# Gathers behind layer 1's last low part, and one DRAM layout of 32 copies for all tiles

**Profile.** One profiled execution on the slowest core, in us unless ns is written; L12 is line 12 of the kernel. 1 busy time (PEld: TensorE's weight loads), 2 busy tenths in 40 slices (PEclk: granted clock), 3 DMA queues, 4 the chain that ended last, 5 costly groups with the idle time before them and its releaser, 6 DMA issues.

```text
span 1423.5 us, 12756 instructions
## 1 busy us (share of the span) xinstructions
PE 1285.5 (90%) x4188; PEld 787.1 (55%) x4188; DVE 1120.5 (79%) x964; ACT 676.9 (48%) x774; POOL 999.5 (70%) x612
## 2 busy tenths in 40 slices
PE   0739999999999999999999999999999999999998
PEld 0416555555555655565655565565555656556656
DVE  1538889878886988898987698988888698889882
ACT  1215554544454544555454455454544555445552
POOL 6808877767884777877776687777777677765652
PEclk9969999999999999999999999999999999999998
DMA  7978988777888588987656466667777777755310
GB/s 218 193 212 217 219 186 207 196 198 199 219 214 190 146 199 218 222 242 255 248 208 216 136 236 222 221 171 195 208 197 204 210 210 216 244 203 195 137 75 1
DMA packets 97539, 281.29 MB, mean 198 GB/s; under 512 B 13359, under 2 KB 23343, under 8 KB 78464
## 3 DMA queue, kind: packets, MB, share of 16 engines
q1 hardware_dynamic: 87232, 277.82, 68.1%
q0 software_dynamic: 10240, 2.64, 1.8%
HBM read 277.79 MB, written 38.47 MB: 222 GB/s over the span
## 4 chain that ended last, share of the span: by engine, by line
PE 28%; POOL 24%; issue 16%; DMA 14%; DVE 13%; ACT 3%; SPq 2%; ACTq 0%; DVEq 0%; POOLq 0%
POOL low L354 16%; DMA right_sb<-x0t 11%; POOL gathered L343 8%; DVE kept L536 6%; PE z_ps L414 6%; PE z_ps L406 6%; PE z_ps L428 5%; PE z_ps L415 5%; PE z_ps L385 3%; DVE low L546 2%; DVE passing_ps L536 2%; DMA x0t<-gathered 2%; ACT high L623 2%; PE spare_ps L460 1%; DVE right_sb L556 1%
## 5 line engine op out<-in xcount | busy, mean ns | idle before, releaser
L354 POOL TENSOR_TENSOR low<-kept,high 128x1024 fp32r<-128x1024 f32 x288 | 691.1, 2402 | 344.5 <-ACT high L623 311.4
L536 DVE TENSOR_TENSOR kept<-x_rows,z_ps 128x1024 f32<-128x1024 f32 x448 | 534.8, 1211 | 81.1 <-ACT z_ps L626 53.9
L623 ACT ACTIVATE high<-kept 128x1024 fp32r<-128x1024 f32 x288 | 305.1, 1059 | 303.9 <-DVE kept L536 200.3
L414 PE MATMUL z_ps<-high,w_high 128*128 128x512 f32 x960 | 420.2, 438 | 26.4 <-ACT high L623 26.2
L428 PE MATMUL z_ps<-low,w_high 128*128 128x512 f32 x960 | 363.2, 458 | 43.2 <-POOL low L354 43.2
L415 PE MATMUL z_ps<-high,w_low 128*128 128x512 f32 x960 | 390.2, 406 | 0.0
L343 POOL DMA_INDIRECT gathered<-in_table,index_sb x320 | 308.2, 963 | 63.8 <-issue 50.4
L546 DVE TENSOR_TENSOR low<-passing_ps,high 128x1024 fp32r<-128x1024 f32 x192 | 234.0, 1219 | 113.4 <-PE z_ps L428 65.6
L406 PE MATMUL z_ps<-kept,w_whole 128*128 128x512 f32 (+1 forms) x640 | 308.7, 600 | 15.1 <-DVE kept L536 15.1
L428 PEld LDWEIGHTS z_ps<-low,w_high 128*128 128x128 f32 x960 | 180.0, 195 | 174.6 <-issue 92.5
L414 PEld LDWEIGHTS z_ps<-high,w_high 128*128 128x128 f32 x960 | 188.8, 197 | 126.1 <-ACT high L623 53.9
(11 more groups left out here) (22 smaller groups left out, 151.2 us busy)
## 6 DMA issues: line engine op xcount, KB each, us to landing
x_rows<-x0c SPq DMA_DIRECT2D x125, 1024.0 KB, 7.5
right_sb<-x0t SPq DMA_DIRECT2D x32, 1792.0 KB
x_rows<-x0c SPq DMA_DIRECT2D x140, 256.0 KB, 5.9
x0c<-x0t SPq DMA_DIRECT2D x22, 640.0 KB
x0c<-x0t SPq DMA_DIRECT2D x28, 320.0 KB
left_sb<-x0t SPq DMA_DIRECT2D x96, 80.0 KB
x0t<-x0t SPq DMA_DIRECT2D x32, 234.0 KB, 3.0
gathered<-in_table,index_sb POOLq DMA_INDIRECT x320, 6.0
```

The costliest lines, as they stand in the source:

```text
L354: nc.gpsimd.tensor_tensor(low_of(k, la, j), product_of(k, la, j), high_of(k, la, j).bitcast(f32), ALU.subtract).then_inc(s_low_gpsimd[la], 1)
L414: nc.tensor.matmul(z, w_high[la][0:p, 2 * i + n, :], moving, start=(j == 0 and n == 0), stop=False)
L536: nc.vector.tensor_tensor(product_of(k, la, j), rows, xk, ALU.mult).then_inc(s_prod[la], 1)
L623: nc.scalar.activation(high_of(k, la, j), product_of(k, la, j), ACT.Copy).then_inc(s_high[la], 1)
```

**Starting point.**

| what | value |
|---|---|
| median of three runs | 1424.59 us |
| the profiled execution's own time | 1425.34 us |
| its span | 1423.5 us |
| mean granted TensorE clock | 0.961 |
| PE busy | 1285.5 us (90%) |
| DVE busy | 1120.5 us (79%) |
| POOL (GpSimd) busy | 999.5 us (70%) |
| ACT busy | 676.9 us (48%) |
| chain that ended last | PE 28%, POOL 24%, issue 16%, DMA 14%, DVE 13% |
| HBM read, written | 277.79 MB, 38.47 MB |

**Computes.**

```python
e = jnp.stack([tbl_0[ids[:, 0]], ..., tbl_38[ids[:, 38]]], axis=1)   # (1024, 39, 16)
x0 = xk = e
for idx, (W, b) in enumerate(params):                                # three layers
    z = jnp.einsum('bhd,bkd,hks->bsd', x0, xk, W) + b[None, :, None]
    z = jax.nn.relu(z)
    if idx != n_layers - 1:
        half = z.shape[1] // 2
        xk = z[:, :half, :]
        direct.append(z[:, half:, :])
    else:
        direct.append(z)
logit = jnp.sum(jnp.concatenate(direct, axis=1), axis=-1)
h = jnp.concatenate([logit, dense_ctx], axis=1)
h = jnp.maximum(h @ W_top1 + b_top1, 0.0)
h = jnp.maximum(h @ W_top2 + b_top2, 0.0)
y = h @ W_top3
```

**Modification.** Seven of the gathers for tile k+4 are issued behind the low part of pair 6 of layer 1 (GpSimd's last one there), and one each behind the low parts of pairs 1, 3 and 5 of layer 2. The copies in DRAM have one layout for all tiles: for each quad of rows, 32 copies side by side, written by two DMAs and read back by one DMA a quad.

```diff
--- before.py
+++ after.py
@@ -20,27 +20,19 @@
 L0_TAIL = (BLOCKS - 1) * OWN_ROWS
 REPEATS = 3
 PAIR_PIECES = (0, 4)
+COPIES = 32
 SCRATCH_ROWS = OWN_ROWS + REPEATS * FIELDS
 CHUNKS = 20
 PAIRS = CHUNKS // 2
 QUAD = 4
 QUADS = CHUNKS // QUAD
 QUAD_RING = 6
-QUAD_COLS = QUAD * COLS
-LAYOUTS = [
-    (16, 5 * QUAD_COLS + 1024, QUAD_COLS, COLS),
-    (16, QUAD_COLS, 16 * QUAD_COLS, COLS),
-    (32, QUAD_COLS, 32 * QUAD_COLS, COLS),
-    (16, CHUNKS * (COLS + 128), QUAD * (COLS + 128), COLS + 128),
-    (32, 5 * QUAD_COLS + 128, QUAD_COLS, COLS),
-]
-GROUP = -(-TILES // len(LAYOUTS))
-COPY_SPACE = 32 * (5 * QUAD_COLS + 1024)
 GATHER = 128
 GATHERS = OWN_ROWS * SAMPLES // GATHER
 GATHERED_RING = 4
 
 KINDS = {1: "PDPDPDPWWW", 2: "WPDPWPDPDP"}
+GATHERS_BEHIND = {1: {6: 7}, 2: {1: 1, 3: 1, 5: 1}}
 LAG = 3
 VECTOR_LAG = 2
 ALL = [(la, j) for la in (1, 2) for j in range(PAIRS)]
@@ -136,7 +128,7 @@
 
         x0t = nc.dram_tensor("x0t", (TILES, SCRATCH_ROWS * SAMPLES, DIM), f32, kind="Internal").ap()
 
-        x0c = nc.dram_tensor("x0c", (TILES, COPY_SPACE), f32, kind="Internal").ap()
+        x0c = nc.dram_tensor("x0c", (TILES, QUADS, COPIES, QUAD * COLS), f32, kind="Internal").ap()
 
         s_ids = sem("ids_loaded")
         s_index = sem("index_ready")
@@ -204,9 +196,6 @@
         stage = kept[:, :, :, :].rearrange("p r n c -> p (r n c)")
         split_stage = {1: stage[:, 0:2 * n_split[1] * SIZE], 2: stage[:, 2 * n_split[1] * SIZE:2 * (n_split[1] + n_split[2]) * SIZE]}
 
-        def spread_done(at):
-            return 16 * sum(1 if LAYOUTS[n // QUADS // GROUP][3] == COLS else QUAD for n in range(at % QUAD_RING, at + 1, QUAD_RING))
-
         block = ctx.enter_context(nc.Block())
 
 
@@ -227,33 +216,13 @@
                 sp.dma_start(bass.AP(after.tensor, after.offset, [[piece, 16], [FIELDS * COLS, REPEATS], [1, piece]]),
                              bass.AP(once.tensor, once.offset, [[piece, 16], [0, REPEATS], [1, piece]])).then_inc(s_repeated, 16)
 
-            def copies_of(k, first, end, q, outer):
-
-                copies, pitch, quad, row = LAYOUTS[k // GROUP]
-                at = x0c[k, first * pitch + q * quad:COPY_SPACE]
-                return bass.AP(at.tensor, at.offset, [[pitch, end - first], outer, [1, QUAD_COLS]])
-
-            def copy_parts(k):
-                return 2 if LAYOUTS[k // GROUP][3] == COLS else 2 * QUADS
-
-            def copied(k):
-                return 16 * sum(copy_parts(n) for n in range(k % 4, k + 1, 4))
-
             def copy(k):
 
-                copies, pitch, quad, row = LAYOUTS[k // GROUP]
-                half = copies // 2
+                half = COPIES // 2
                 for a in range(2):
-                    if row == COLS:
-                        start = rows_of(k, QUAD * a, SCRATCH_ROWS)
-                        quads = bass.AP(start.tensor, start.offset, [[0, half], [2 * QUAD_COLS, QUADS], [1, QUAD_COLS]])
-                        sp.dma_start(copies_of(k, half * a, half * (a + 1), 0, [quad, QUADS]), quads).then_inc(s_copied[k % 4], 16)
-                    else:
-                        for q in range(QUADS):
-                            at = x0c[k, half * a * pitch + q * quad:COPY_SPACE]
-                            start = rows_of(k, QUAD * (2 * q + a), SCRATCH_ROWS)
-                            rows = bass.AP(start.tensor, start.offset, [[0, half], [COLS, QUAD], [1, COLS]])
-                            sp.dma_start(bass.AP(at.tensor, at.offset, [[pitch, half], [row, QUAD], [1, COLS]]), rows).then_inc(s_copied[k % 4], 16)
+                    start = rows_of(k, QUAD * a, SCRATCH_ROWS)
+                    quads = bass.AP(start.tensor, start.offset, [[0, half], [2 * QUAD * COLS, QUADS], [1, QUAD * COLS]])
+                    sp.dma_start(x0c[k, :, half * a:half * (a + 1), :].rearrange("q n c -> n q c"), quads).then_inc(s_copied[k % 4], 16)
 
             def sides(k):
 
@@ -275,16 +244,11 @@
                 if tile >= 0:
                     sp.wait_ge(s_prod[2], PAIRS * tile + 2 * quad + 2)
                 if q == 0:
-                    sp.wait_ge(s_copied[k % 4], copied(k))
-                copies, pitch, quad, row = LAYOUTS[k // GROUP]
+                    sp.wait_ge(s_copied[k % 4], 2 * 16 * (k // 4 + 1))
+                copies = x0c[k, q, :, :].unsqueeze(1)
                 r = (QUADS * k + q) % QUAD_RING
-                if row == COLS:
-                    sp.dma_start(x0_rows[:, r, :, :].rearrange("p c s -> p (c s)"),
-                                 copies_of(k, 0, copies, q, [0, 128 // copies])).then_inc(s_x0[r], 16)
-                else:
-                    for i in range(QUAD):
-                        at = x0c[k, q * quad + i * row:COPY_SPACE]
-                        sp.dma_start(x0_rows[:, r, i, :], bass.AP(at.tensor, at.offset, [[pitch, copies], [0, 128 // copies], [1, COLS]])).then_inc(s_x0[r], 16)
+                sp.dma_start(x0_rows[:, r, :, :].rearrange("p c s -> p (c s)"),
+                             copies.broadcast_to([COPIES, 128 // COPIES, QUAD * COLS])).then_inc(s_x0[r], 16)
 
             sp.dma_start(index_sb[:, :], ids).then_inc(s_ids, 16)
             sp.dma_start(base_sb[:, :], base).then_inc(s_ids, 16)
@@ -363,10 +327,9 @@
                 for la in (1, 2):
                     for j in of_kind(la, "P"):
                         subtract(k, la, j)
-                        gather(k + 4, g)
-                        g += 1
-                for g in range(g, GATHERS):
-                    gather(k + 4, g)
+                        for _ in range(GATHERS_BEHIND[la].get(j, 0)):
+                            gather(k + 4, g)
+                            g += 1
 
 
         @block.tensor
@@ -516,7 +479,7 @@
 
                 at = QUADS * k + j // 2
                 if la == 1 and j % 2 == 0:
-                    dve.wait_ge(s_x0[at % QUAD_RING], spread_done(at))
+                    dve.wait_ge(s_x0[at % QUAD_RING], 16 * (at // QUAD_RING + 1))
                 if j == 0:
                     dve.wait_ge(s_z[la - 1], 3 * k + 3 if la == 1 else 3 * k + 2)
                 if KINDS[la][j] == "D":
```

**Effect.** The edit saved 7.9% of the run time.

The kernel after takes 1312.3 us, the median of four runs (1311.16 to 1313.86), against 1425.16 us of the kernel before in the same series: a ratio of 0.9209, 95% interval 0.9194 to 0.9225, 112.9 us less.

What follows compares the result with a forecast made beforehand. The prediction took GpSimd's order of work, in layer 2 above all, to bound the kernel. From 1424.6 us it took 87 us for the gathers and 25 us for the layout, giving 1312 us, range 1285 to 1348 us.

Steps and rivals of the forecast that it cites:

- GpSimd bound the tile, in layer 2 above all: Whole kernel before: GpSimd's order of work sets a period of 40.4 us, with layer 2's 19.0 us just GpSimd's own work.
- Seven gathers fit into GpSimd's idle time between the layers at no cost: Ahead of layer 2: seven gathers, 7 to 9 us, go into 10.9 us of GpSimd idle time and cost nothing.
- A period of 37.3 us, 3.1 us less in each of 28 tiles, 87 us: GpSimd's period per tile: 40.4 us falls to 37.3 us by moving gathers, 87 us over 28 tiles.
- the 0.7 us set aside: Per tile: 0.7 us of delay from layer 2's three gathers and transfers the last tiles lack, over their 36.6 us.
- 25 us for the layout: All tiles with 16 copies: going to 32 copies was credited 25 us in all.
- 44 us between two stretches of the trace: 40 to 330 us (16 copies, 49.4 us a tile) against 625 to 920 us (32, 41.8): 44 us over 5.9 tiles.
- More bytes written by 32 copies as the way to a slower kernel: About 21 tiles write 0.64 MB more; if transfers were the limit, 69 us more and 1449 us; slower had chance 0.02.

**Why the prediction was right.**

The prediction was 1312 us and the time is 1312.3 us. The main cause of the gain of 112.9 us is that both of two loops of nearly equal length were opened: GpSimd's order of work (40.4 us a tile) and, with 16 side by side copies of whole quads, the slow reading of these copies (about 41 us a tile). The prediction saw the first and gave the second a lump sum, so its mechanism was right in part, and that it met the time to 0.3 us is luck. Point by point:

- **GpSimd bound the tile, in layer 2 above all: held, but it was not alone.** GpSimd's loop took 40.4 us a tile in most tiles from 14 on. In tiles 0 to 7 (16 copies of whole quads) the slow spreads, which are the reads of the copies into SBUF, and the transfers behind them made a second loop, and a tile took 41.0 to 42.4 us. With the gathers moved alone the kernel took 1378.62 us (47.4 us less), with the layout alone 1401.17 us (24.9 us less), with both 112.9 us less. After both, TensorE sets the pace: it is busy for 298.84 of 300 us, and a tile takes 36.65 us, or 49.6 us where the small network is worked too.
- **Seven gathers fit into GpSimd's idle time between the layers at no cost: held.** The block takes 8.4 us of the 10.9 us and GpSimd still idles 2.29 us. That it is the place was shown by the opposite: seven gathers behind layer 2's last low part and three behind layer 1's made the period 45.4 us and the time 1554.58 us.
- **A period of 37.3 us, 3.1 us less in each of 28 tiles, 87 us: right in size, the period a little shorter.** It is 36.65 us; the 0.7 us set aside for the three gathers of layer 2 and for the transfers wasn't needed. Against that, a tile before took 39.6 us and not 40.4 where the granted clock stayed at 1.00, and the three tiles with the small network gained only 0.8 us each (50.4 to 49.6 us). These errors cancel: with the layout already changed, moving the gathers brings 1401.17 - 1312.3 = 88.9 us, 3.2 us a tile.
- **25 us for the layout: right in size, but a guess, and only in this order.** Alone it brought 24.9 us; in the two profiled executions, 21.2 us apart, 8.3 us are at the start and 13.6 us in tiles 0 to 14. The prediction read 44 us between two stretches of the trace and credited 25 us of them without a row that divides them; that it hit 24.9 us is luck. What it did not say is that its two terms do not add in the other order: with the old layout the gathers bring 47.4 us and not 87, and the layout then 66 us. Its stretch of 40 to 330 us, at 49.4 us a tile, held the start (tile 0's layer 2 began at 105.0 us); from there to tile 7 a tile took 41.0 to 42.4 us.
- **More bytes written by 32 copies as the way to a slower kernel: fell.** Half the bytes written (16 copies) was 129 us slower, 1441.36 us. With 32 copies written and 16 read the kernel took 1440.99 us: it is the reading from 16 copies, eight partitions on each, that costs and not the writing, and the spreads landed after 11.6 us instead of 5.3 us. With 16 copies the DMA engines were busy all the time while spreads were under way and moved 220 GB/s (609 to 629 us), where they moved 347 GB/s at a share of 0.90 with 32 copies (657 to 669 us).
- **Not in the sum:** the end, from tile 28 on, is 2.9 us longer than before.

In the trace of the kernel before, the second loop stood in two places. One is ScalarE's waits for right_sb, the transfer that loads layer 0's right operands and is issued behind the spreads. From 105 to 690 us (engine and tile, what it waited for: us in all, times, longest):

```profile
ACT spare_ps L612 <- DMA right_sb<-x0t: 70.3, 12, 7.1
```

The other is the chain that ended last: from 105 to 395 us right_sb has 34.5% of it, and GpSimd's low parts have 4.9%. Right_sb itself is not the cause. With right_sb asked for ahead of the spreads, and 16 copies, the time stayed at 1436.08 us and VectorE waited 131.1 us for the spreads instead. The train of transfers as a whole takes too long, since the DMA engines read the copies slowly, and putting right_sb first did not shorten it.

The Trainium skill, in "DMA: Bandwidth & Descriptors", section "Anatomy of one DMA — SWDGE (gpsimd) path", says that DMA engines do not wait on semaphores, since a wait happens on the issuing sequencer ahead of dispatch. The traces agree for these transfers, which SyncE issues: VectorE's product ended at 198.03 us, the spread that waited for it was issued at 198.04 us, and left_sb and right_sb behind it in the same queue from 198.65 and at 199.91 us. In "Perfetto Trace Analysis", section "Optimization Strategy", it says that a kernel can have several regimes with a different most-contended engine in each; here the stretches of tiles are such regimes (moving the gathers alone left tiles 0 to 7 at 289.8 us, 290.3 before, and took 21.2 us from tiles 14 to 21).

**What to carry to other kernels.**

Where two loops through different engines have nearly the same period, opening one gives no more than their difference: here moving the gathers alone gave nothing in tiles 0 to 7 (290.3 to 289.8 us), the layout alone 8.5 us, and both together 34.2 us. Before a gain is booked for the engine in the chain, look in the same stretch for the next wait (here 5 to 7 us for right_sb in 11 of the first 14 tiles) and take the pace of a stretch that lacks the suspected cost as the floor. Work that only must be done some time goes into the idle time of its engine: the same ten gathers cost nothing in one place (36.65 us a tile, as in tiles that gather nothing) and 242 us in another.

**What the runs showed of the hardware.**

- Spreads of 1024 KB that read 8 KB pieces landed after a median of 5.3 us with four partitions on each piece and after 11.6 us with eight. While spreads with eight were under way the DMA engines were busy all the time at 220 GB/s, and right behind them right_sb went at 377 to 387 GB/s; with four they moved 347 GB/s at a share of 0.90. It isn't a matter of the pitch between copies alone: with the gathers moved and the old layouts, a tile away from the small network took 40.2 to 42.4 us with 44 KB between the copies (tiles 0 to 7) and 41.0 to 42.5 us with 8 KB (up to tile 12). Yet 16 copies of single rows of 2 KB, also with eight partitions on each, were fast enough in the same kernel: tiles 21 to 28 took 269.2 us, at a DMA share of 0.80 where the stretch with 32 copies had 0.68. Whether it is the number of readers, the size of the piece or the range of addresses read at a time was not tried apart.
- The end of the kernel after is longer than before at the same work. Windows of after, then of before, ahead of and in the last tile's layer 2, which starts on GpSimd at 1270.09 us in after and at 1384.41 us in before (each window of before lies 114.3 us later):

```profile
1260.00:1270.00 10.00, 7.24 (x17) 3.16 (x16) 4.58 (x6) 3.02 (x4) 0.00 (x0) 0.86 0.00 1
1270.00:1280.00 10.00, 10.00 (x31) 6.26 (x30) 7.99 (x8) 3.83 (x6) 5.35 (x3) 0.80 0.00 0
```

```profile
1374.30:1384.30 10.00, 7.15 (x18) 2.80 (x17) 4.60 (x7) 3.01 (x4) 0.00 (x0) 1.00 0.00 1
1384.30:1394.30 10.00, 9.92 (x37) 6.41 (x38) 8.00 (x8) 3.86 (x6) 7.07 (x3) 1.00 0.00 0
```

The granted clock is 0.86 and 0.80 in after and 1.00 in before, so TensorE spent part of these 20 us at the lower of its two levels (1.2 GHz); from the first two low parts of layer 2 to the next it was 9.3 us instead of 7.0. Up to there TensorE had done the same in both: in the first of the two windows it was busy for 7.24 us of 10 in after and for 7.15 us in before. What made the clock fall in one and not in the other is open. The kernels with one part of the change alone had the longer end too (150.9 and 151.6 us).
